# A three-layer graph network on one core: reshaped compares, gather indices two laps ahead, and sums turned one unit later

### What is the reference?

```python
h = relu(layernorm(x))                       # x: (6250, 64), edges sorted by dst
for l in range(3):                           # "layer rounds", 200000 edges
    m   = relu(concat(h[dst], h[src], edge_attr) @ msg_w[l] + msg_b[l])
    agg = segment_sum(m, dst)
    h   = relu(concat(h, agg) @ upd_w[l] + upd_b[l])
x = x + h
h = relu(layernorm(x))                       # last stage: softmax aggregation
msg = relu(h[src]) + 1e-7
w = segment_softmax(msg * t, dst)
out = x + mlp(segment_sum(msg * w, dst) + h)
```

### What was edited?

In the layer rounds the compares read `away` as three rows of 342 and write `oh` as two rows of 513, 1026 elements where 1024 are needed; the last stage keeps two rows of 512. Three index loads are started earlier: the indices of lap n+2 are loaded once lap n's last gather is in. TensorE turns the sums of unit w-1 between the message products and the picks of unit w; one extra `turn_sums` ends the round.

```diff
+NEAR = 2 * (UE + 1)
+AWAY = NEAR // 3 + 2
-        near = sb("near", [P, 2 * UE], I32)
-        away = sb("away", [P, LAPS, 2 * UE], I16)
-        oh = sb("oh", [P, OH_SLOTS, 2 * UE], BF16)
+        near = sb("near", [P, NEAR], I32)
+        away = sb("away", [P, LAPS, 3 * AWAY], I16)
+        oh = sb("oh", [P, OH_SLOTS, 2, NEAR // 2 + 1], BF16)
+        def near_rows(late):
+            if late:
+                return near[:, :].rearrange("p (h e) -> p h e", h=2)[:, :, 0:UE]
+            return near[:, :].rearrange("p (r e) -> p r e", r=3)
+        def away_rows(q, late):
+            if late:
+                return away[:, q, 0:2 * UE].rearrange("p (h e) -> p h e", h=2)
+            return away[:, q, :].rearrange("p (r e) -> p r e", r=3)[:, :, 0:NEAR // 3]
+        def hot_rows(n, late):
+            return oh[:, n, :, 0:UE if late else NEAR // 2]
...
                         if j % LAP == 1:
                             sp.wait_ge(s_ready, freed(w, 2))
                             load_keep(i * LAPS + (q + 1), 1 - q)
-                            sp.wait_ge(b_ready, freed(w, 2))
-                            load_idx(i * LAPS + (q + 1), 1 - q)
                             sp.wait_ge(away_ready, (l * TURNS + i) * LAPS + (q + 1))
                             load_near(i * LAPS + (q + 1))
+                        if j % LAP == LAP - 2:
+                            sp.wait_ge(gathered[slot(j)], (l * TURNS + i) * 128 + 128)
+                            load_idx(i * LAPS + (q + 2), q)
...
             load_idx(0, 0)
+            load_idx(1, 1)
...
-                        act.wait_ge(s_turned, done(w))
+                        act.wait_ge(s_turned, done(w) + l + 1)
...
+            def turn_sums(w, r):
+                pe.wait_ge(s_ready, done(w))
+                pe.wait_ge(so_ready, freed(w, 2))
+                for k in range(K):
+                    ins = pe.transpose(psS[r][:, k * P:(k + 1) * P], by_k(sT[:, r, :], k), ident[:, :])
+                ins.then_inc(s_turned, 1)
...
+                        turn_sums(w - 1, 1 - r)
                         if x == 0:
                             pe.wait_ge(pre_ready, freed(w, 1))
                         for a in range(x * LAP, (x + 1) * LAP):
                             pick(t, q, a)
                         if dense(j):
                             pe.matmul(psD[:, :], wc[:, :], At[:, r, :], start=False, stop=True, skip_group_check=True)\
                                 .then_inc(b_ready, 1)
-                        pe.wait_ge(s_ready, done(w))
-                        pe.wait_ge(so_ready, freed(w, 2))
-                        for k in range(K):
-                            ins = pe.transpose(psS[r][:, k * P:(k + 1) * P], by_k(sT[:, r, :], k), ident[:, :])
-                        ins.then_inc(s_turned, 1)
+                turn_sums(l * UNITS + (UNITS - 1), 1)
...
-                ts(away[:, q, :], near[:, :], node_f[:, 0:1], None, ALU.subtract).then_inc(away_ready, 1)
+                ts(away_rows(q, late), near_rows(late), node_f[:, 0:1], None, ALU.subtract).then_inc(away_ready, 1)
...
-                ts(oh[:, oh_at(q, a), :], away[:, q, :], float(a), None, ALU.is_equal).then_inc(oh_ready, 1)
+                ts(hot_rows(oh_at(q, a), late), away_rows(q, late), float(a), None, ALU.is_equal).then_inc(oh_ready, 1)
```

More of the change, by code:

```diff
@@ L60 @@
 PIECES = 3
+NEAR = 2 * (UE + 1)
+AWAY = NEAR // 3 + 2
+assert NEAR % 3 == 0 and NEAR // 2 % 2 == 1
 LATE = (10, 10, 10, 10, 9, 0, 0)
@@ L270, in build @@
         pool_turn = sem("pool_turn")
+        sp_turn = sem("sp_turn")
         pe_turn = sem("pe_turn")
@@ L335, in build @@
         keep_next = keep_d[:, 1:1 + HALF].rearrange("h (l e) -> h l e", e=PAD)
-        rows_l = src_rows.rearrange("(l e) -> l e", e=2 * UE)
+        rows_l = src_rows.rearrange("(l e) -> l e", e=NEAR)
         attr_u = attr.rearrange("c (u e) -> u c e", e=UE)
@@ L426, in round_edges @@
                             sp.wait_ge(s_ready, freed(w, 2))
+                            sp.sem_inc(sp_turn, 1)
                             load_keep(i * LAPS + (q + 1), 1 - q)
-                            sp.wait_ge(b_ready, freed(w, 2))
-                            load_idx(i * LAPS + (q + 1), 1 - q)
                             sp.wait_ge(away_ready, (l * TURNS + i) * LAPS + (q + 1))
+                            sp.sem_inc(sp_turn, 1)
                             load_near(i * LAPS + (q + 1))
+                        if j % LAP == LAP - 2:
+                            sp.wait_ge(gathered[slot(j)], (l * TURNS + i) * 128 + 128)
+                            sp.sem_inc(sp_turn, 1)
+                            load_idx(i * LAPS + (q + 2), q)
                         sp.wait_ge(b_ready, freed(w, 2))
@@ L471, in turn @@
                     load_keep(i * LAPS + (q + 1), 1 - q, keep_next)
-                    sp.wait_ge(b_ready, done(v + LAYERS * UNITS))
-                    load_idx(i * LAPS + (q + 1), 1 - q)
-                    sp.wait_ge(away_ready, (i + LAYERS * TURNS) * LAPS + (q + 1))
+                    sp.wait_ge(away_ready, (i + LAYERS * TURNS) * LAPS + (q + 2))
+                    sp.sem_inc(sp_turn, 1)
                     load_near(i * LAPS + (q + 1))
+                    if not last:
+                        sp.wait_ge(gathered[slot(q * LAP + FETCHED - 1)], i * 128 + (LAYERS * TURNS * 128 + 128))
+                        sp.sem_inc(sp_turn, 1)
+                        load_idx(i * LAPS + (q + 2), q)
             with sp.Fori(0, TURNS - 1) as i:
@@ L709, in back @@
                 w = v + LAYERS * UNITS
-                act.wait_ge(s_turned, done(w))
+                act.wait_ge(s_turned, done(w) + LAYERS)
                 store_slot(w, j)
@@ L802, in pick @@
                     for h in range(2):
-                        ins = pe.matmul(psD[D * h:D * h + D, :], pieces[:, a, s, :], oh[:, n, h * UE:(h + 1) * UE],
+                        ins = pe.matmul(psD[D * h:D * h + D, :], pieces[:, a, s, :], oh[:, n, h, 0:UE],
                                         start=(a == 0 and s == 0), stop=False, skip_group_check=True)
                 ins.then_inc(oh_used, 1)
+            def turn_sums(w, r):
[4 more added lines that the diff above has]
+                ins.then_inc(s_turned, 1)
             def round_edges(l):
+                pe.wait_ge(dve_turn, l + 1)
                 pe.wait_ge(edge_weights_in, l * 32 + 32)
@@ L1052, in tiles, with spread, hot @@
                 return a[:, c0:c0 + n].unsqueeze(2).broadcast_to([P, n, D])
-            def spread(n, q):
+            def spread(n, q, late=False):
                 dve.wait_ge(near_loaded, n * 16 + 16)
-                ts(away[:, q, :], near[:, :], node_f[:, 0:1], None, ALU.subtract).then_inc(away_ready, 1)
-            def hot(t, q, a):
+                ts(away_rows(q, late), near_rows(late), node_f[:, 0:1], None, ALU.subtract).then_inc(away_ready, 1)
+            def hot(t, q, a, late=False):
                 n = (t * LAPS + q) * NT + a
                 if a == 0:
-                    dve.wait_ge(away_ready, t * LAPS + q + 1)
+                    dve.wait_ge(away_ready, t * LAPS + q + (2 if late else 1))
                 dve.wait_ge(oh_used, freed(n, OH_SLOTS))
-                ts(oh[:, oh_at(q, a), :], away[:, q, :], float(a), None, ALU.is_equal).then_inc(oh_ready, 1)
+                ts(hot_rows(oh_at(q, a), late), away_rows(q, late), float(a), None, ALU.is_equal).then_inc(oh_ready, 1)
             def split(value, ready, count, used, n):
@@ L1110, in round_edges @@
                         dve.wait_ge(m_ready, done(w))
-                        dve.wait_ge(s_turned, freed(w, 2))
+                        dve.wait_ge(s_turned, freed(w, 2) + l + 1)
                         nc.vector.tensor_tensor_scan(sT[:, r, :], kept, psK[:, :], sT[:, 1 - r, UE - 1:UE],
@@ L1209, in back @@
                 tt(weighted(r), rise, message_bank(j)[:, :], ALU.mult).then_inc(weighted_ready, 1)
-                dve.wait_ge(s_turned, freed(w, 2))
+                dve.wait_ge(s_turned, freed(w, 2) + LAYERS)
                 nc.vector.tensor_tensor_scan(afill[:, r, :], psF[:, :], rise,
@@ L1222, in late_hot @@
                 for a in late_steps(x):
-                    hot(i + LAYERS * TURNS, q, a)
+                    hot(i + LAYERS * TURNS, q, a, late=True)
             def turn(i, last=False):
@@ L1231, in turn @@
                     if j % LAP == 4 and not (last and j // LAP == LAPS - 1):
-                        spread((i + LAYERS * TURNS) * LAPS + (j // LAP + 1), 1 - j // LAP)
+                        spread((i + LAYERS * TURNS) * LAPS + (j // LAP + 1), 1 - j // LAP, late=True)
+            spread(LAYERS * ALL_LAPS, 0, late=True)
+            dve.wait_ge(away_ready, LAYERS * ALL_LAPS + 2)
             for a in range(LAP, LATE[0]):
-                hot(LAYERS * TURNS, 0, a)
+                hot(LAYERS * TURNS, 0, a, late=True)
             front(0, 0)
@@ L1286 @@
```

(6 more changed lines are left out.)

### Where does the old version spend its time?

How to read it: one execution, slowest core, us unless ns; L and a number is a source line. 1 busy time by engine, 2 the same in 40 slices (tenths; PEclk the granted TensorE clock), 3 DMA queues, 4 the chain that set the end, 5 groups by cost and what they waited for, 6 DMA issues and landing times. The chain is left out here.

```text
span 7865.9 us, 145823 instructions
## 1 busy us (share of the span) xinstructions
PE 6519.8 (83%) x45919; PEld 3696.5 (47%) x45919; DVE 5236.7 (67%) x9173; ACT 1669.5 (21%) x2928; POOL 5753.0 (73%) x5779
## 2 busy tenths in 40 slices
PE   2699999999579999999949999999985777777777
PEld 1355555555345555555525555555543444444444
DVE  6466666666456666666636666666667888888886
ACT  0011111111111111111111111111113455555453
POOL 3777777777677777777767777777766777777774
PEclk9988999999789998899969999999887888888886
DMA  8344444444234444444414444444432444444442
GB/s 338 79 108 111 108 106 108 107 108 107 56 98 108 108 106 108 111 108 107 107 48 106 107 109 107 108 108 106 108 98 71 131 130 129 130 129 131 129 131 87
DMA packets 1180132, 884.39 MB, mean 112 GB/s; under 512 B 802627, under 2 KB 954886, under 8 KB 1179462
## 3 DMA queue, kind: packets, MB, share of 16 engines
q1 hardware_dynamic: 731414, 318.56, 16.2%
q10 hardware_dynamic: 262720, 361.38, 12.9%
q0 software_dynamic: 185456, 195.90, 11.8%
HBM read 500.86 MB, written 374.35 MB: 111 GB/s over the span
## 5 line engine op out<-in xcount | busy, mean ns | idle before, releaser
L531 POOL DMA_INDIRECT G<-table,idx x5376 | 5334.3, 992 | 1679.7 <-issue 1653.5
L803 PE MATMUL psN<-oh,pieces 128*64 128x512 bf16 x32928 | 3858.8, 392 | 1.0 <-issue 0.6
L803 PEld LDWEIGHTS psN<-oh,pieces 128*64 128x64 bf16 x32928 | 1858.4, 113 | 1761.6 <-issue 219.0
L1065 DVE TENSOR_SCALAR oh<-away 128x1024 bf16<-128x1024 int16 x5488 | 2058.7, 433 | 192.3 <-PE psN L803 115.3
L1101 DVE TENSOR_TENSOR_SCAN afill<-keep,afill,psV 128x512 f32<-128x512 uint8 x588 | 752.3, 1279 | 1002.0 <-PE psV L820 987.3
L626 ACT ACTIVATE psN<-pre 128x512 f32<-128x512 f32 x588 | 353.9, 602 | 2526.8 <-DVE pre L1105 2524.1
L630 ACT ACTIVATE So<-psS 128x512 f32<-128x512 f32 x588 | 351.0, 597 | 2354.6 <-PE psS L844 2354.6
L1105 DVE TENSOR_TENSOR pre<-afill,psB 128x512 f32<-128x512 f32 x504 | 346.6, 688 | 660.1 <-PE psB L829 660.1
L829 PEld LDWEIGHTS psB<-ident,G 128*128 128x128 f32 x4032 | 558.7, 214 | 471.2 <-issue 428.9
L1112 DVE TENSOR_TENSOR_SCAN sT<-keep,sT,psN 128x512 f32<-128x512 uint8 x588 | 747.3, 1271 | 0.0
L820 PE MATMUL psV<-ident,V 128*128 128x128 f32 x2352 | 393.6, 295 | 371.3 <-DMA V<-start_rows 253.2
(11 more groups left out here) (144 smaller groups left out, 3506.2 us busy)
## 6 DMA issues: line engine op xcount, KB each, us to landing
V<-start_rows SPq DMA_DIRECT2D x1176, 128.0 KB
sums<-So ACTq DMA_DIRECT2D x1176, 128.0 KB
numden<-So ACTq DMA_DIRECT2D x392, 256.0 KB
G<-table,idx POOLq DMA_INDIRECT x5376
near<-src_rows SPq DMA_DIRECT2D x112, 512.0 KB
start_rows<-So ACTq DMA_DIRECT2D x32, 1617.0 KB, 12.0
keep<-keep_d SPq DMA_DIRECT2D x226, 224.0 KB
maxima<-big ACTq DMA_DIRECT2D x196, 256.0 KB
```

Source lines behind the costliest of these rows:

```text
L531: pool.indirect_dma_start(out=G[:, g, k, h, :], out_offset=None, in_=table, in_offset=bass.IndirectOffsetOnAxis(ap=idx[:, q, c + 2 * k + h ...
L803: ins = pe.matmul(psD[D * h:D * h + D, :], pieces[:, a, s, :], oh[:, n, h * UE:(h + 1) * UE], start=(a == 0 and s == 0), stop=False, skip_ ...
L1065: ts(oh[:, oh_at(q, a), :], away[:, q, :], float(a), None, ALU.is_equal).then_inc(oh_ready, 1)
```

### How fast was the old version?

| | us |
|---|---|
| median of 3 executions | 7868.54 (7867.98 to 7870.46) |
| profiled execution, its own time | 7867.73 |
| profiled execution, span | 7865.9 |
| busy: TensorE products / VectorE / GpSimd / ScalarE | 6519.8 / 5236.7 / 5753.0 / 1669.5 |
| mean granted TensorE clock | 0.877 of full |

### What happened to the run time?

Slower: a run takes 0.69% more time than it did.

The changed kernel takes 7922.19 us (median of 4 executions, 7914.74 to 7926.96) against 7869.5 us of the kernel before beside it: a ratio of 1.0069, 95% interval 1.0054 to 1.0084. It is slower by 0.7%.

The account below looks back on a forecast made before the run. GpSimd (62.5 us a lap) and TensorE (63 us) bound the layer rounds together; 210 us from shorter gathers plus some 30 us, less some 20 us to VectorE, gave 7,640 us, range 7,560 to 7,750, faster with chance 0.85.

Parts of the forecast that it names:

- GpSimd limits at 1.30 us a gather, and at 1.25 us with reshaped compares: Layer rounds: GpSimd's 48 gathers set 62.5 us a lap; unhindered by compares, 59.9 us, saving 210 us in three layers.
- A compare at half rate takes about 0.69 us: VectorE in layer rounds: reshaped compares slow to the 512-step add's time, making 8.1 us a unit against GpSimd's 8.5.
- the case for slower: VectorE's compares drop to quarter rate, about 1.3 us each; 12.3 us a unit, ending near 9,800 us; slower had chance 0.10.
- VectorE is close behind as third limit, some 20 us: Layer rounds: VectorE's 8.1 us a unit lies close under GpSimd's 8.5, so some 20 us of the gain may be lost.
- The wait of the dense unit is filled with the next unit's products, so TensorE's lap falls by 3.05 and 1.39 us, to 59 us or less: TensorE in layer rounds: products fill the 3.05 us wait and later picks quicken, from 63 us a lap; alone gains little.
- Some 30 us from TensorE's shorter lag at the end of each round and from earlier indices in the last stage: Round ends and last stage: some 30 us saved, on top of the 210 us from shorter gathers.

### Why was the prediction wrong?

The prediction was 7,640 us in a range of 7,560 to 7,750; measured were 7,922. The main cause: TensorE, set free from its wait for the dense unit's sums, ran into another of the same size, for a load of start rows that SyncE issues only after the same sums. With that load alone moved ahead in SyncE's order, the changed kernel took 7,664.8 us, inside the range; the load's place costs 257 us.

- *GpSimd limits at 1.30 us a gather, and at 1.25 us with reshaped compares*: right. A gather fell from 997 to 944 ns and 0.30 us of issue. With the load moved, a lap took 60.0 us against a forecast of 59.9. With the load moved and the compares back in two plain rows, a gather took 987 ns and the kernel 166 us more. The Trainium skill, "SBUF — State Buffer", section "SBUF: two separate sides", has GpSimd locked out from writing DMA descriptors while VectorE runs in a two-port mode. These runs agree: 987 ns beside compares of 441 ns, 944 ns beside compares of 682.
- *A compare at half rate takes about 0.69 us*: right, 0.682 us on average, 0.62 us in a row (three in 1.87 us). A quarter of the rate, the case for slower, did not come up. The Trainium skill, "VectorE: DVE Perf Modes", section "What auto-detection actually checks", which the prediction cited, has a two-port mode only where the outermost dimensions are both even or equal. These runs fit: 3 against 2 rows run slower (682 ns against 441) and spare GpSimd.
- *VectorE is close behind as third limit, some 20 us*: it cost at most a few: with the load moved, GpSimd kept its 1.25 us, VectorE being busy 87.6% of the time.
- *The wait of the dense unit is filled with the next unit's products, so TensorE's lap falls by 3.05 and 1.39 us, to 59 us or less*: this step failed. The wait was filled, from 257 us in all to 63, but the lap stayed: behind the first turn of each round, a turn of two laps took 126.5 us on average, 126.2 before. The prediction took what was saved at one wait as saved for the lap, without asking what the engine needs next and when that arrives. What it needs is the start rows of the next unit but one. They are loaded behind masks and compare numbers that SyncE only asks for once the dense unit's sums are there. That was 12.5 us ahead of their use before and is 5.4 us ahead now; the load lands after 9.7. New waits of 4.0 us a lap took the place of 3.06 us, and the lower clock came along (0.50 of full behind the new wait too). With the sums turned at the end of their unit again, the rounds end at 5,929.6 us instead of 5,930.8: moving them was worth nothing as the loads stood.
- *Some 30 us from TensorE's shorter lag at the end of each round and from earlier indices in the last stage*: wrong, and no row stood behind it. GpSimd's wait for a round's last sums grew from 40 us to about 104; only with the load moved did it fall, to 34. The earlier indices brought a wait instead: in the first lap of each round TensorE stood 8.6 to 8.8 us for start rows whose load is queued behind an index load that waits for the lap's last gather. The last stage became 18 us longer (1,895.0 to 1,913.1 us). TensorE shows a second wait without a visible cause at each turn there, 19.1 us in all, and across all eight kernels the loop's length follows this wait (1,741.1 us with 0.6, 1,742.2 with 0.3, 1,749.2 with 9.2, 1,758.6 to 1,763.0 with 18.1 to 21.9).

The 53 us by which the kernel is slower (59 in the profiled executions) are thus some 40 us in the rounds, where the exchange of waits lost a little, the early index load brought a wait of its own and the faster GpSimd found no use, and 18 us in the last stage.

Three things stay open. Whether the start rows come late because they are asked for late, or because 961 KB lie in front of them in the same queue, was not separated by a run: the kernel with the load moved changes both. The traces allow an estimate. Where TensorE waited for such a load, it started 7.05 us after the load's issue with the 961 KB in front (median of 81 in the changed kernel), and 3.8 us after it with only indices and attributes in front (median of 42 with the load moved, before the sixth unit of a turn's second lap), so some 3 of the 4 us are the bytes. What the reshaped compares cost by themselves is open too, since no run has them without the early index load. And why TensorE waits at the turns of the last stage is argued rather than shown: shifting its loop in the program changed the wait from 19.1 to 9.2 us, but did not remove it. The Trainium skill, "Runtime: NRT & Kernel Launch", section "Instruction fetch mechanics", says that a branch to code that is not loaded stalls until it is fetched. For VectorE the trace agrees in kind, since some 60 packets of an instruction queue came and went with its waits (40 before, 101 in the changed kernel, 41 with the loop moved by 14 increments); for TensorE no run here shows it.

### What carries over to other kernels?

When a wait is filled with other work, the engine reaches everything behind it earlier: list for each of its next operands what releases the load, and how long before its use, and see which slack is smaller than the wait that was removed. Loads with near deadlines belong ahead of large ones with far deadlines in an in-order queue, above all ahead of those that first wait for an event: here one such order cost 257 us, and an index load moved earlier held up other start rows by up to 9 us. A faster second engine is worth nothing until the first one's period falls: here gathers of 944 ns instead of 997 left a turn at 126.5 us, 126.2 before, while the start rows came late, and shorter gathers brought 166 us once they came in time.

### What did the runs show of the hardware?

- VectorE and GpSimd: a compare of 1024 int16 elements in plain rows takes 441 ns, and the gathers of the same stretch 987 ns on average; as three rows into two of another length it takes 682 ns, and the gathers stay at 944.
- TensorE: after a wait of 4.33 us the granted clock was 0.50 of full for 5.8 us, the lower of its two levels (1.2 of 2.4 GHz), and the products ran at about half speed (2.07 and 2.08 us instead of 1.12 and 1.16). By estimate from these rows and their neighbours, the wait cost some 3 us beyond its own length.
- SyncE's queue: a unit's start rows (2 x 128 KB) were used 7.05 us after the load's issue with 961 KB of other loads in front of it, and 3.8 us after it with only indices and attributes (medians, where TensorE waited for them).
- Adding nothing but 14 semaphore increments in front of a loop took away 38 us of waits on VectorE at the loop's turns; 100 increments did not.
